# Casting and doubling the high halves of the keys on GpSimd, in one piece of four tiles, in place of ScalarE's two pieces

## The diff under test

ScalarE no longer writes the high parts of the next batch's keys in slots 19 and 21. GpSimd does so, four copies behind one wait for the normalised keys, between its copy of the gate into `rows` and its work on the score. In the first batch it does so ahead of its other work. The keys of batch 0 stay on ScalarE.

```diff
-        KEYS_SLOTS = (19, 21)
...
+            def a_stack_keys(b):
+
+                pool.wait_ge(a_qn, b.at(1, 1))
+                pool.wait_ge(a_stT, b.at(T, 0))
+                alone(pool)
+                for t in range(T):
+                    last = pl.tensor_copy(stack_parts(1, t, 0, 2), heads_of(t, 1).unsqueeze(2).to_broadcast([128, H, 2, DH]))
+                last.then_inc(a_stack_k, 1)
+
-            def c_make_rows(b):
+            def c_make_rows(b, nxt):
...
                 pl.tensor_copy(rows[:, :, ROW_GATE:ROW_GATE + D], mod_c[:, 3:4, :].to_broadcast([128, T, D])).then_inc(c_rows, 1)
+                if nxt is not None:
+                    a_stack_keys(nxt)
                 pool.wait_ge(c_sig, b.at(1, 1))
...
                 if not first:
                     c_rstd_h(prev)
-                    c_make_rows(prev)
+                    c_make_rows(prev, b.plus(1) if later else None)
+                else:
+                    a_stack_keys(b.plus(1))
...
-                        if s in KEYS_SLOTS:
-                            n = KEYS_SLOTS.index(s)
-                            a_stack_keys(b.plus(1), range(2 * n, 2 * n + 2))
```

More of the change, by code:

```diff
@@ L526, in _ @@
             c_rstd_h(b)
-            c_make_rows(b)
+            c_make_rows(b, None)
             c_scatter(b)
@@ L570, in a_square, with a_stack_keys @@
                 nc.scalar.square(qk_sq[:, t, :], banks[t % len(banks)][:, 0:2 * D]).then_inc(a_sq, 1)
-            def a_stack_keys(b, tiles=range(T)):
+            def a_stack_keys(b):
                 act.wait_ge(a_qn, b.at(1, 1))
-                need(act, a_stT, b.at(T, 0))
-                for t in tiles:
+                for t in range(T):
                     last = nc.scalar.copy(stack_parts(1, t, 0, 2), heads_of(t, 1).unsqueeze(2).to_broadcast([128, H, 2, DH]))
-                if T - 1 in tiles:
-                    last.then_inc(a_stack_k, 1)
+                last.then_inc(a_stack_k, 1)
             def c_copy_hT(b):
```

## The computation

```python
h = layernorm(x) * (1 + ca) + sa
q = rms_norm(proj(Wq), qn_w); k = rms_norm(proj(Wk), kn_w); v = proj(Wv)   # 16 heads of 8
attn = softmax(einsum('bhnd,bhmd->bhnm', q, k) * scale)
x = x + ga * (attn @ v) @ Wo.T
h = layernorm(x) * (1 + cb) + sb
...
x = x + gb * (shared_swiglu(h) + routed_swiglu(h * sigmoid(top logit), top-1 of 32 experts))
```

## Baseline

| | us |
|---|---|
| time, median of 3 (lowest to highest) | 898.42 (898.36 to 898.82) |
| the profiled execution's own time | 901.14 |
| its span | 899.0 |
| TensorE matmul busy | 831.0 (92%) |
| ScalarE busy | 667.6 (74%) |
| VectorE busy | 634.8 (71%) |
| GpSimd busy | 223.0 (25%) |
| exponentials, L565, x512 | 508.6; idle before them 102.5, ended by the scores of TensorE |
| key casts on ScalarE, L577, x64 | median 0.406 each; 60 of them stand in the slots of the batches |
| low parts on VectorE, L787, x128 | 39.0; mean 0.376, median 0.284 each |

### One profiled run, no edit

One profiled execution on the slowest core, in us unless ns is written; L12 is line 12 of the kernel. 1 busy time (PEld: TensorE's weight loads), 2 busy tenths in 40 slices (PEclk: granted clock), 3 DMA queues, 4 the chain that ended last, 5 costly groups with the idle time before them and its releaser, 6 DMA issues.

```text
span 899.0 us, 18457 instructions
## 1 busy us (share of the span) xinstructions
PE 831.0 (92%) x5655; PEld 382.5 (43%) x5656; DVE 634.8 (71%) x2241; ACT 667.6 (74%) x1092; POOL 223.0 (25%) x297
## 2 busy tenths in 40 slices
PE   3499999999999999999999999999999879999994
PEld 1223334343434343444443434434343355666662
DVE  8655969686868777786869696969673474666663
ACT  1398988888888888897979797888889604666652
POOL 2000131212212130303121212121212222655553
PEclk9599999999999999999999999999999989999997
DMA  2993020202011020202010202020101255555551
GB/s 64 309 325 97 1 67 2 66 2 65 22 45 46 22 66 2 67 1 66 2 67 1 66 1 67 1 66 2 48 10 40 95 157 146 157 148 150 151 142 39
DMA packets 47680, 65.03 MB, mean 72 GB/s; under 512 B 5230, under 2 KB 39175, under 8 KB 47568
## 3 DMA queue, kind: packets, MB, share of 16 engines
q1 hardware_dynamic: 40736, 46.32, 18.3%
q0 software_dynamic: 6656, 16.93, 5.1%
q10 hardware_dynamic: 176, 0.40, 0.1%
HBM read 40.11 MB, written 24.56 MB: 72 GB/s over the span
## 4 chain that ended last, share of the span: by engine, by line
PE 73%; DVE 13%; issue 5%; ACT 4%; DMA 3%; SPq 1%; POOL 0%; DVEq 0%; POOLq 0%; ACTq 0%
PE pv L1291 22%; PE sc L1280 13%; PE sc L1476 6%; PE ps_a L1225 5%; DVE stack L787 4%; PE ps_c L1369 3%; PE ps_a L1241 3%; PE ps_a L1360 3%; ACT arena L565 2%; PE ps_a L1361 2%; PE ps_c L1325 2%; DMA stack<-expert_rows 2%; PE ps_c L1313 2%; PE pv L1299 1%; DVE ffn_t L917 1%
## 5 line engine op out<-in xcount | busy, mean ns | idle before, releaser
L565 ACT ACTIVATE arena<-sc 128x1024 f32<-128x1024 f32 x512 | 508.6, 1029 | 102.5 <-PE sc L1280 102.3
L1291 PE MATMUL pv<-arena,vx 128*32 128x512 f32 x2048 | 273.6, 606 | 0.8 <-ACT arena L565 0.8
L1280 PE MATMUL sc<-arena 32*128 32x512 f16 x1024 | 182.1, 386 | 12.3 <-ACT arena L565 10.8
L1280 PEld LDWEIGHTS sc<-arena 32*128 32x128 f16 x1024 | 45.5, 91 | 222.5 <-issue 115.3
L536 POOL DMA_INDIRECT out<-o_tok,m_id x80 | 78.5, 981 | 70.0 <-issue 40.7
L1476 PE MATMUL sc<-wgu,qk_sq 128*128 x160 | 83.0, 601 | 0.4 <-DVE qk L1145 0.4
L508 POOL DMA_INDIRECT expert_rows<-rows,place_i x64 | 64.1, 1002 | 76.0 <-DVE rows L929 51.3
L1139 DVE SCALAR_TENSOR_TENSOR qk<-qk,sc 128x256 f32<-128x256 f32 x80 | 33.7, 421 | 49.9 <-ACT qk L647 49.8
L647 ACT ACTIVATE qk<-sc 128x256 f32<-128x256 f32 x80 | 30.6, 383 | 49.5 <-PE sc L1476 49.5
L1291 PEld LDWEIGHTS pv<-arena,vx 128*32 128x32 f32 x2048 | 40.3, 108 | 59.8 <-issue 37.8
L737 DVE TENSOR_TENSOR qk<-ps_a,wn_all 128x256 f32<-128x256 f32 x61 | 25.5, 418 | 52.6 <-ACT qk_sq L570 52.6
(11 more groups left out here) (241 smaller groups left out, 1364.6 us busy)
## 6 DMA issues: line engine op xcount, KB each, us to landing
stack<-expert_rows SPq DMA_DIRECT2D x51, 194.0 KB
expert_rows<-tmp_c SPq DMA_DIRECT2D x2, 3104.0 KB, 20.0
mod_c<-mod_rows SPq DMA_DIRECT2D x16, 256.0 KB, 3.6
wgu<-in_L_ffn_routed_gate_w SPq DMA_DIRECT2D x1, 4096.0 KB, 22.5
wgu<-in_L_ffn_routed_up_w SPq DMA_DIRECT2D x1, 4096.0 KB, 33.2
z<-in_L_attn_x SPq DMA_DIRECT2D x14, 256.0 KB, 3.4
hT<-expert_rows SPq DMA_DIRECT2D x10, 194.0 KB
h_a<-expert_rows SPq DMA_DIRECT2D x10, 194.0 KB
```

What stands on the lines that cost most here:

```text
L565: nc.scalar.activation(probs[s % NP], sc[s % 2][:, :], ACT.Exp, scale=c_reg).then_inc(exp_done, 1)
L1280: last = te.matmul(sc[s % 2][:, n * N:(n + 1) * N], qks[p][q, 1, g, t * 128:(t + 1) * 128], qks[p][q, 0, g, :], start=True, stop=True)
L1291: last = te.matmul(pv[g // 2][32 * j:32 * j + 32, :], vx[p][:, t, g * HG + j, :], probs[(2 * u + j // 2) % NP][:, j % 2 * N:(j % 2 + 1) * ...
```

## Measured

Change in run time: +0.45%.

| | before | after |
|---|---|---|
| time, median (lowest to highest), 17 runs each | 900.42 (898.30 to 902.96) | 904.49 (901.27 to 908.38) |
| ratio | | 1.0045, 95% interval 1.0031 to 1.0059 |
| profiled execution's own time, span | 901.14, 899.0 | 901.27, 899.1 |
| ScalarE busy | 667.6 | 651.7 |
| VectorE busy | 634.8 | 640.2 |

The change makes the kernel slower by 0.45%. The two profiled executions have the same span, as the one of after is the fastest of its 17 runs; the difference has to be read inside them, in the attention stage. A good landmark there is the first instruction of the second layer norm on GpSimd, once a batch. First the timeline of the kernel before, GpSimd alone (start us, us, engine, line, what; idle before and releaser): the landmarks of the first, a middle, the next, the 15th and the last batch.

A forecast was written before the change was run, and what follows sets the result against it. TensorE was taken to pace the kernel where the change acts, VectorE close behind. 15 batches x (0.4 hold - 0.1 relief) = 4.5 us on 898.4 gave about 903 us, between 896.5 and 912.

The forecast's parts named there:

- The time: Whole kernel: 898.4 + 4.5, about 903 us; chance 0.17 for faster, 0.25 for within 0.2%, 0.58 for slower.
- The hold: GpSimd's four new copies and VectorE's four query casts hold each other up, 0.3 to 0.7 us; about 0.4 reaches TensorE.
- one or two tenths: Slack, in us, by which a delay put on VectorE is reduced before it lands on TensorE.
- one row: TensorE's transposes of the stack sit idle for 0.39 us until VectorE has written ffn_h, so VectorE's delay lands on TensorE.
- another pair: Eight low-part instructions took 2.54 us in place of about 1.7 while GpSimd's product ran for 1.09 us from 321.03.
- ScalarE's relief: Taking 0.71 us of key casts twice a batch from ScalarE buys almost nothing: 0 to 0.2 us a batch.
- The row behind it: ScalarE's exponential at 316.03 starts only as the scores issued at 315.60 arrive, so the casts' delay is absorbed.
- GpSimd's own time: GpSimd's new copies: 0.3 us a tile of 256, 1.3 us for four, done long before the low parts at 319.92.
- The strongest way to the other side: GpSimd's one-input copies don't hold VectorE; ScalarE starts tanh and exponentials 0.1 to 0.2 us sooner every batch: 896.2 us.

The follow-up runs named there:

- the cheap run: The change, except that GpSimd starts its four key casts when VectorE has written the high parts of the queries; 899.78 us, ratio 0.9993 to the kernel before.

## Review

### Why the prediction was right, and which of its terms were off

The main cause of the slowdown: GpSimd's casts of the keys and VectorE's casts of the queries run at the same time and hold each other up. VectorE's four take 1.36 us in place of 0.90 in a steady batch, 0.3 us of the difference reaches TensorE, and over the 14 batches from the second to the 15th this is 4.4 us. It was shown in two directions. With GpSimd's casts started behind VectorE's the kernel took 899.78 us, as before (ratio 0.9993, 0.9974 to 1.0012), and the query casts 0.89 us. With GpSimd casting unrelated tiles at the place of the change, and ScalarE keeping the keys, VectorE's took 1.33 us, the 14 batches 3.9 us longer, and the kernel 906.98 us (ratio 1.0070, 1.0043 to 1.0098; about 2 us of that lie outside these batches and are not explained).

- **The time.** Forecast was 898.4 + 4.5, about 903 us, and slower the likeliest. Measured was a median of 904.49 against 900.42 for the kernel before, 4.1 us more (ratio 1.0045, 1.0031 to 1.0059). The base had moved, since three runs stood behind 898.42 and 17 behind 900.42; the difference held.
- **The hold.** Forecast was 0.3 to 0.7 us a batch on VectorE, with 0.4 reaching TensorE. Measured were 0.46 and 0.29 to 0.31. The difference is slack: before the change VectorE's ffn_h had been ready about 0.2 us before TensorE started the FFN matmul that waits for it, with the change that matmul starts 0.05 us behind it. The forecast took "one or two tenths" off 0.3 to 0.7 and landed a tenth high. That VectorE is the carrier was read rightly from one row, in which TensorE's stack transposes idle for 0.39 us until ffn_h. That wait is as long with the change, as TensorE takes up the delay about 6 us earlier: counted from the scores at the start of that stretch, its routing matmul comes 0.15 us later than before the change and its FFN matmul 0.29 us. Two readings were loose. VectorE does not double the queries right behind the normalisation: two FFN products stand between, so GpSimd is 0.54 us ahead of it. And it does not run wholly without gaps, since it waits 0.17 us for ScalarE's tanh.
- **The evidence used for it.** The forecast inferred the hold from another pair, VectorE's low parts beside GpSimd's product: in the kernel before, one of the eight beside the product takes 1.13 us, the others 0.28. This carried over to casts in kind, not in size: no query cast was held for a whole GpSimd cast more, they rose from 0.29 to at most 0.48 us each. The Trainium skill, page "SBUF — State Buffer", section "Who interferes with whom", has VectorE and GpSimd share a pair of ports, which a cast in a two-port mode and an operation with two SBUF inputs contend for, the latter with a GpSimd operation that reads SBUF, and which one of them holds for a whole instruction. The trace agrees on the casts and the low parts, which are held, and on the product with PSUM as one input, which is not (0.42 us beside GpSimd's casts). It does not agree for products with both inputs in SBUF beside GpSimd's power function, which are not held (1.13 us for four, with it and without). It agrees less on the amount. From 313.86, with 0.54 us of GpSimd's 1.44 done, the rest of 0.90 and VectorE's 0.90 in strict turns would have ended at 315.66; VectorE ended at 315.22.
- **ScalarE's relief, the step that failed.** The forecast gave 0 to 0.2 us in every batch, 0.1 in the sum. The kernel without any key casts shows 0.2 us for 14 batches together, about nothing, and 1.1 us in the first one alone. There ScalarE's exponentials run without a gap and TensorE waits for them, which the forecast, made from one middle batch, did not look at. The sum came out near by luck: 1.5 us were forecast, 1.1 happened. The row behind it could not settle this either. The exponential that was said to start only as its scores arrive starts as ScalarE's own tanh ends, too (316.06 us). Without the casts ScalarE idles there for 0.38 us, and the exponential still starts 0.43 us behind the start of its scores, as before: that shows that the scores set its start.
- **GpSimd's own time, mis-sized.** The forecast put 0.3 us on a tile and 1.3 us on four (four times 0.3 is 1.2), scaled from its f32 copy of 512 elements in 0.60 us. The cast of 256 takes 0.404 us undisturbed and 0.45 disturbed (medians), four 1.44 and 1.55 us. It cost nothing by itself in a steady batch: the low parts need the keys 5.7 us later.
- **The strongest way to the other side** was that one-input copies of GpSimd would not hold VectorE up. The casting of unrelated tiles, beside which VectorE's casts took 1.33 us in place of 0.90, rules that out. The 896.2 us that was put on it lies below 896.5, the lower end of the range.

The sum after the fact, from the two traces: 14 batches x 0.31 = 4.4 us lost, 1.2 us gained ahead of them (0.1 of it an earlier start), 3.1 us net at the end of the attention stage. The measured 4.1 us, with an interval from 2.8 to 5.3 us, covers that; whether there is another microsecond behind the stage stays open, since that part varied by 4.7 us between the five profiles, in no order of what was changed.

### What to carry to other kernels

Work that moves to an idle GpSimd need not be free if VectorE runs casts, or operations with two SBUF inputs, at that moment. Look for a place beside VectorE's work on PSUM or, as in the cheap run here, beside its searches for the top expert; here a start 1.6 us later took the whole cost in the batches away. Relief of an engine counts only where its wait ends last, and that differs between the first batch and the steady ones, so look at both. When the scatter between runs is as large as the effect, compare landmarks (an instruction that comes once a batch) inside the stage that the change touches.

### What the runs showed of the hardware

- GpSimd's casts from f32 to f16 with 256 elements a partition take 0.404 us (median of 60) against 0.60 us for its f32 copy of 512: 1.6 against 1.2 ns an element. How much of that is a fixed part was not measured. ScalarE takes 0.406 us for the same cast, VectorE 0.286.
- The collision costs both sides: VectorE's casts rose from a median of 286 to 358 ns, at most 484, GpSimd's from 404 to 450.
- Not all of GpSimd's work holds VectorE up. Its power function of 4 elements takes 1.04 us from 304.96 after the change, and VectorE's two-input products over the same time, which read SBUF only, take 1.13 us for four. Four products of the same shape, which read SBUF only too, take as long at 307.17, where GpSimd stands idle:

```profile
304.96 1.04 POOL L481 TENSOR_TENSOR rstd_c<-rstd_c,neg_half 128x4 f32<-128x4 f32 x1
```

```profile
305.00 1.13 DVE L866 SCALAR_TENSOR_TENSOR h_c<-z,mv_c,mod_c 128x128 f32<-128x128 f32 x4
...
307.17 1.13 DVE L875 SCALAR_TENSOR_TENSOR h_c<-h_c,rstd_c,mod_c 128x128 f32<-128x128 f32 x4
```

Each of the eight takes 0.343 to 0.347 us.
